# Attention of a four-block layer rebuilt on row-tiled products, with part of the scaling of queries and keys on GpSimd

## The chip, the cores and the metric

The kernel runs on the 8 cores of one Trainium2 chip. Each core works alone on 4 of the 32 samples, and no core waits for another. The metric is the device time of the slowest core, in microseconds (us), as the median of several runs; lower is better.

## The reference, cut to what matters

x is 32 samples of 128 tokens by 128 features. Four blocks follow one another, each added to x. The second is a transformer block in hyperbolic coordinates (the maps `logmap0` and `expmap0` only rescale rows), the third a low-rank adapter whose factors depend on the sample. The change touches the attention of the second and the weights of the third:

```python
q = _to_heads(plin(xm, w_q, b_q))
k = _to_heads(plin(xm, w_k, b_k))
v = _to_heads(plin(xm, w_v, b_v))
qt, kt, vt = (logmap0(q), logmap0(k), logmap0(v))
scores = jnp.einsum('bhqd,bhkd->bhqk', qt, kt) / math.sqrt(HD)
attn = jax.nn.softmax(scores, axis=-1)
out_h = expmap0(jnp.einsum('bhqk,bhkd->bhqd', attn, vt))
attn_out = plin(_from_heads(out_h), w_o, b_o)
attn_t = g_msa * logmap0(attn_out)
x = mobius_add(residual, expmap0(attn_t))
...
u = jnp.einsum('btd,bdr->btr', x, a2)
mid = jnp.einsum('btd,dl->btl', x, base_down) + jnp.einsum('btr,blr->btl', u, b2)
mid = jax.nn.gelu(mid, approximate=False)
v = jnp.einsum('blr,btl->btr', b1, mid)
out = jnp.einsum('btl,kl->btk', mid, base_up) + jnp.einsum('bkr,btr->btk', a1, v)
```

There are 16 heads of 8 features, so a product of queries and keys contracts over only 8.

## The kernel before

Everything is written by hand, one instruction stream for each engine, with named semaphores between them; each engine runs its stream strictly in the order of the code. G = 4 is the samples of a core, HALF = 2, QUADS = 4 groups of four heads. Tokens lie on the 128 partitions (T = 128), features along a row (D = 128). The helpers `mm` (L1150) and `tp` (L1154) issue every product and every transpose of TensorE (PE), so most PE rows carry one of these two lines. An fp32 product is two MATMUL records, one in F32R is one. `link` waits for a small VectorE (DVE) operation before the next one reads its result.

The stages on a core: mixing and layer norm, the projection to queries, keys and values (`heads`, L823), the norms of all heads (`head_norms`, `head_clips`), then attention. `scaled(b)` (L850) multiplies the queries and keys of sample b by their clipped factors. To keep fp32 accuracy with F32R products, each scaled value is then split into a high and a low part: `high_part` on ScalarE (ACT, L513) or a cast on DVE (L921), `low_part` on DVE (L906) or GpSimd (POOL, L383). Eight transposes (`split_columns`) bring a sample's doubled queries and keys into two PSUM banks. `queries_to_diagonal` (ACT, L529) and `to_columns` (DVE, L862) copy queries, 32 rows at a time, into the block diagonal of `q_diag`, whose other blocks were zeroed once; `keys` (L534) copies the keys. `scores(u)` is one 128x512 F32R product for four heads, `exps(u)` (L519) one 128x512 exponential, `weigh(u)` four products with 9 columns each (8 features and the row sum). u runs over 16 (4 samples, 4 quads), with three PSUM banks for scores and four tiles of `probs`.

The output side of a sample: `outputs_out` (L868) copies the weighted values out of PSUM, `output_rows` transposes them back (4 transposes into ROWS_BANK), `normalised` (L873, L874) divides by the row sums, `output_columns` transposes again, `normalised_columns` (L879) copies, `output` multiplies by w_o, `output_biased` (L883) adds the bias, `output_gated` (L890) applies the gate, `output_dot` (L895) and `output_squares` (ACT, L538 to L540) form sums. Columns and products of the samples lie in banks of their own (`ATT_BANKS`); ROWS_BANK is free again once `normalised` has read it. After that `moebius("mb1", ...)` (L956 to L995) is a chain of some 45 small DVE operations on 128x4 tiles which ends with the factors `near` and `far`.

Beside that chain the adapter's weights are made: `wdu` products of the low-rank factors on PE (tile `lowT`, rows 32b to 32b+7 for sample b), a copy out of PSUM on ACT (L591), the base matrices added on POOL (`wuT` at L421, `wd` at L427), a product `wuw` of `wuT` on PE and its copy on ACT (L610). `keep_warm` issues products on a zero block of `q_diag` whose results nobody reads.

## Time and profile before

| | us |
|---|---|
| median of 3 runs (97.31 to 98.4) | 97.46 |
| span of the profiled execution, slowest core (core 0) | 94.3 |
| spans of the eight cores | 91.0 to 94.3 |
| busy PE / DVE / ACT / POOL on core 0 | 79.0 / 71.2 / 48.1 / 34.2 |

The span runs from the first to the last instruction of a core. The total time of the profiled execution itself is not among the figures, only its span; the median of the runs lies 97.46 - 94.3 = 3.2 us above it, for what precedes the first instruction and follows the last. All positions below are us from the start of core 0's span. Attention takes the stretch from about 30 to 57.8, `moebius` from 57.8 to 66.

### The profile page before, as it was taken

What the parts mean: (1) busy time and instruction counts of PE and PEld (TensorE: products, weight loads), DVE (VectorE), ACT (ScalarE), POOL (GpSimd) and SP (SyncE); (2) the same over time, 40 slices, a digit from 0 to 9 for tenths busy, and PEclk for the clock granted to TensorE, in tenths of its full rate; (3) what the DMA queues carried; (4) which work ended last, traced back from release to release, by engine and by line L of the source; (5) the groups of instructions that cost most, each with busy time, mean ns of one, the idle gap of its engine ahead of it and who ended that gap; (6) DMA issues with size and microseconds to landing.
All of it is one profiled execution on the core that took longest, in us unless ns stands there. A gap on an engine that the chain in (4) does not pass through costs nothing. (4 is left out here: it accounts for less than half of the span.)

```text
span 94.3 us, 1773 instructions; the slowest of 8 cores (91.0 to 94.3 us)
## 1 busy us (share of the span) xinstructions
PE 79.0 (84%) x524; PEld 59.9 (63%) x524; DVE 71.2 (75%) x326; ACT 48.1 (51%) x133; POOL 34.2 (36%) x80
## 2 busy tenths in 40 slices
PE   3986399999999957699999789991399789989790
PEld 3986288999535545264654567770189689678580
DVE  0599813741998599978666687998989799988980
ACT  5001018327054999979797463400843546967340
POOL 3286299802100400139950000392068037500500
PEclk9999755555899999999999999999957958999999
DMA  2977849950000061000000000000000000000003
GB/s 37 144 242 175 276 78 283 375 243 17 0 7 0 2 193 57 28 10 0 3 0 0 7 0 0 3 0 0 0 0 0 0 7 0 0 3 0 0 0 111
DMA packets 2299, 5.43 MB, mean 58 GB/s; under 512 B 313, under 2 KB 1474, under 8 KB 2162
## 3 DMA queue, kind: packets, MB, share of 16 engines
q1 hardware_dynamic: 2146, 5.19, 19.2%
q10 hardware_dynamic: 144, 0.13, 0.4%
q8 instruction: 4, 0.07, 0.3%
q14 instruction: 5, 0.04, 0.1%
HBM read 4.99 MB, written 0.33 MB: 56 GB/s over the span
## 5 line engine op out<-in xcount | busy, mean ns | idle before, releaser
L1150 PE MATMUL psum<-q_diag 128*128 128x512 f32 x37 | 10.9, 416 | 0.0
L1150 PE MATMUL psum<-q_diag,kT 128*128 128x512 f32 x16 | 7.5, 479 | 2.5 <-ACT q_diag L529 1.8
L519 ACT ACTIVATE probs<-psum 128x512 f32<-128x512 f32 x16 | 8.9, 600 | 1.2 <-PE psum L1150 1.2
L1150 PE MATMUL psum<-ident 128*128 128x128 f32 x32 | 7.3, 401 | 1.5 <-POOL ident L333 1.5
L474 ACT ACTIVATE stats<-stats 128x4 f32<-128x4 f32 (+1 forms) x9 | 1.9, 206 | 12.1 <-DVE stats L728 7.1
L1150 PEld LDWEIGHTS psum<-q_diag 128*128 128x128 f32 x37 | 6.4, 190 | 2.1 <-issue 0.8
L1150 PEld LDWEIGHTS psum<-ident 128*128 128x128 f32 x32 | 6.4, 296 | 1.5 <-POOL ident L333 1.5
L1150 PE MATMUL psum<-probs,vx 128*9 128x128 f32 x128 | 6.3, 275 | 0.0
L862 DVE CAST q_diag<-psum 32x512 fp32r<-32x512 f32 x8 | 5.4, 680 | 0.8 <-PE psum L1154 0.7
L1150 PEld LDWEIGHTS psum<-q_diag,kT 128*128 128x128 f32 x16 | 3.1, 195 | 4.2 <-DVE q_diag L862 3.1
L421 POOL TENSOR_TENSOR wuT<-wud_raw,late_sb 128x512 f32<-128x512 f32 x1 | 1.3, 1290 | 11.9 <-ACT wud_raw L591 11.9
L1154 PE MATMUL psum<-ident,xn 128*128 128x128 f32 x8 | 2.4, 390 | 3.6 <-DVE xn L1017 3.6
L1150 PE MATMUL psum<-f_sb 128*128 128x257 f32 x8 | 4.0, 655 | 1.6 <-DMA f_sb<-in_f 1.6
L529 ACT ACTIVATE q_diag<-psum 32x512 fp32r<-32x512 f32 x8 | 4.7, 588 | 0.7 <-PE psum L1154 0.6
L1154 PEld LDWEIGHTS psum<-ident,xn 128*128 128x128 f32 x8 | 1.5, 190 | 4.4 <-issue 3.7
L1154 PE MATMUL psum<-ident,split 128*128 128x128 f32 x32 | 4.3, 276 | 0.0
L1150 PEld LDWEIGHTS psum<-probs,vx 128*9 128x9 f32 x128 | 2.0, 88 | 3.6 <-ACT probs L519 2.1
L596 ACT ACTIVATE xy<-qkv,stats 128x128 f32<-128x128 f32 x4 | 1.3, 391 | 5.7 <-DVE stats L993 5.7
L1154 PEld LDWEIGHTS psum<-ident,split 128*128 128x128 f32 x32 | 3.6, 141 | 0.7 <-issue 0.4
L868 DVE COPY oT<-psum 128x512 f32<-128x512 f32 x4 | 2.7, 686 | 1.7 <-PE psum L1150 1.7
L388 POOL TENSOR_TENSOR vx<-qkv,hn 128x128 f32<-128x128 f32 x4 | 1.6, 409 | 5.8 <-DVE hn L842 5.8
L1150 PEld LDWEIGHTS psum<-f_sb 128*128 128x128 f32 x8 | 2.4, 330 | 2.0 <-DMA f_sb<-in_f 1.7
(324 smaller groups left out, 235.0 us busy)
## 6 DMA issues: line engine op xcount, KB each, us to landing
w_sb<-in_w SPq DMA_DIRECT2D x1, 2048.0 KB, 16.9
f_sb<-in_f SPq DMA_DIRECT2D x1, 514.0 KB, 7.6
gates<-gates_dram SPq DMA_DIRECT2D x1, 512.0 KB, 4.3
wada_sb<-in_w_ada SPq DMA_DIRECT2D x1, 384.0 KB, 5.5
late_sb<-in_late SPq DMA_DIRECT2D x1, 320.0 KB, 9.9
x_sb<-in_x SPq DMA_DIRECT2D x1, 256.0 KB, 2.8
wqkv<-in_w_qkv SPq DMA_DIRECT2D x1, 192.0 KB, 6.0
bqkv<-in_b_qkv SPq DMA_DIRECT2D x1, 192.0 KB, 6.2
```

What stands on the lines that cost most here:

```text
L388: P.tensor_tensor(vx[:, b, :, 0:HD], qkv[:, b, 2 * D:3 * D].rearrange("t (h d) -> t h d", d=HD), clip.unsqueeze(2).broadcast_to([T, HEADS, ...
L421: P.tensor_tensor(wuT[:, :, :], wud_raw[:, :, 1, :], base_up_sb.unsqueeze(1).broadcast_to([D, G, D]), ALU.add).then_inc(sem("wuT_ready"), 1)
L474: link(A.activation(out_ap, v, ACT.Ln, scale=1 / squared))
L519: A.activation(probs[:, u % PROBS, :, :].rearrange("t j q -> t (j q)"), bank(S_BANKS[u % len(S_BANKS)]), ACT.Exp, scale=SCORE_SCALE).then_ ...
L529: A.activation(q_diag[rows, b % 2, :, j, :], psum[rows, Q_BANK, :].rearrange("p (a t) -> p a t", a=QUADS), ACT.Copy)\
L596: A.activation(x2_part[:, b, :], x1c[:, b, :], ACT.Copy, scale=S("near", b)).then_inc(sem("x2_part"), 1)
L862: V.tensor_copy(q_diag[rows, b % 2, :, j, :], psum[rows, Q_BANK, :].rearrange("p (a t) -> p a t", a=QUADS))\
L868: V.tensor_copy(oT[:, b % 2, :, :].rearrange("p a t -> p (a t)"), bank(OT_BANKS[b % 2])).then_inc(sem("oT_ready"), 1)
L1150: return nc.tensor.matmul(out_ap, lhsT, rhs, start=start, stop=stop)
L1154: return nc.tensor.transpose(out_ap, in_ap, ident[0:n, 0:n])
```

## The change

Queries and keys are no longer split and doubled. Two plain fp32 transposes bring a sample's queries and keys (128 features each) into columns, the keys of samples 1 to 3 and the queries into the same bank. One DVE product with a 0/1 mask makes the diagonal of all queries (`queries`), and the scores of four heads are an fp32 product over 32 rows, so that the four quads of a sample use four different groups of 32 rows of the array. `exps` covers two quads (128x1024) at once. `weigh` writes 32 rows for a pair of heads, with the second head accumulated on the first, so that the weighted values of a sample fill 256 columns and need two transposes back, not four. The rows, the columns and the output of samples 0 to 2 now all lie in one bank (ROWS_BANK), the bias is added by a product over one row, and `output_rows(b)` waits for `o_read`, which `output_squares(b - 1)` on ACT posts. `keep_warm` reads a tile `zeros`. The adapter's base matrices are added by PE, in a 128x256 product with the identity, and the two POOL additions are gone. The scaling of samples 0 and 1 stays on DVE, that of samples 2 and 3 moves to POOL.

```diff
+        Q_BANK, K_BANKS, S_BANKS, OT_BANKS, ROWS_BANK, LAST_BANK = 6, (7, 6, 6, 6), (4, 2), (0, 1), 7, 6
...
+        ON, OUT = cols_of(2 * T, D), cols_of(3 * T, D)
+
+        def last_or(b, cols):
+            return bank(ROWS_BANK if b < G - 1 else LAST_BANK, cols=cols)
...
+        def k_columns(b):
+            return bank(K_BANKS[b], cols=cols_of(T, T))
...
+            def scaled(b):
+                clip = hn[:, b // HALF, 5, 0:NH].rearrange("t (g n) -> t g n", g=HALF)[:, b % HALF, 0:2 * HEADS]
+                P.tensor_tensor(qk[:, b, :].rearrange("t (n d) -> t n d", d=HD), qkv[:, b, 0:2 * D].rearrange("t (n d) -> t n d", d=HD),
+                                clip.unsqueeze(2).broadcast_to([T, 2 * HEADS, HD]), ALU.mult).then_inc(sem("qk_scaled_pool"), 1)
 
             for half in range(2):
                 pool.wait_ge(sem("clips_ready"), half + 1)
+                if half == 1:
+                    for b in range(HALF, G):
+                        scaled(b)
                 for b in range(half * HALF, (half + 1) * HALF):
-                    if b == G - 1:
-                        low_part(b)
                     values(b)
...
-            pool.wait_ge(sem("wud_raw"), 1)
-            pool.wait_ge(sem("late_in"), 16)
-            P.tensor_tensor(wuT[:, :, :], wud_raw[:, :, 1, :], base_up_sb.unsqueeze(1).broadcast_to([D, G, D]), ALU.add).then_inc(sem("wuT_ready"), 1)
...
-            P.tensor_tensor(wd[:, :, :], wud_raw[:, :, 0, :], base_down_sb.unsqueeze(1).broadcast_to([D, G, D]), ALU.add).then_inc(sem("wd_ready"), 1)
...
-            def exps(u):
+            def exps(b, p):
...
-                A.activation(probs[:, u % PROBS, :, :].rearrange("t j q -> t (j q)"), bank(S_BANKS[u % len(S_BANKS)]), ACT.Exp,
+                A.activation(probs[:, u % PROBS, :, :, :].rearrange("t a j q -> t (a j q)"),
+                             psum[:, S_BANKS[p]:S_BANKS[p] + 2, :].rearrange("t k n -> t (k n)"), ACT.Exp,
                              scale=SCORE_SCALE).then_inc(sem("exp_done"), 1)
 
...
+            def keys(b):
...
+                    act.wait_ge(sem("gate_rows"), 1)
+                else:
+                    act.wait_ge(sem("q_diag"), b + 1)
                 if b >= 2:
-                    act.wait_ge(sem("scores_done"), 4 * (b - 1))
...
+                    act.wait_ge(sem("scores_done"), 2 * (b - 1))
+                A.activation(kT[:, b % 2, :], k_columns(b), ACT.Copy).then_inc(sem("kT_ready"), 1)
...
             def output_squares(b):
-                act.wait_ge(sem("ob_ready"), b + 1)
-                A.activation(junk_act[:, 0, b, :], ob[:, b, :], ACT.Square, accum_out=S("osq", b))
                 act.wait_ge(sem("gated1_ready"), b + 1)
+                A.activation(junk_act[:, 0, b, :], last_or(b, OUT), ACT.Square, accum_out=S("osq", b)).then_inc(sem("o_read"), 1)
                 A.activation(junk_act[:, 1, b, :], gated1[:, b, :], ACT.Square, accum_out=S("gsq", b)).then_inc(sem("o_squares"), 1)
...
             for b in range(G):
-                for a in range(QUADS):
-                    exps(b * QUADS + a)
...
+                exps(b, 0)
+                if b + 1 < G:
+                    keys(b + 1)
+                exps(b, 1)
+                if b == 0:
+                    act.wait_ge(sem("shift_summed"), 1)
+                    A.activation(shift_sums[:, :, :].rearrange("t n g -> t (n g)"), bank(SUMS_BANK, cols=slice(0, NV * G)), ACT.Copy)\
+                        .then_inc(sem("shift_sums"), 1)
+                if b >= 2:
+                    output_squares(b - 2)
+            output_squares(G - 2)
...
+            def queries(b):
+                dve.wait_ge(sem("qk_columns"), b + 1)
                 if b >= 2:
-                    dve.wait_ge(sem("scores_done"), 4 * (b - 1))
...
+                V.tensor_tensor(q_diag[:, b % 2, :, :], bank(Q_BANK, cols=slice(0, T)).unsqueeze(1).broadcast_to([128, 4, T]),
+                                mask4[:, :].unsqueeze(2).broadcast_to([128, 4, T]), ALU.mult).then_inc(sem("q_diag"), 1)
...
+            def output_gated(b):
                 dve.wait_ge(sem("o_done"), b + 1)
-                V.tensor_tensor(ob[:, b, :], bank(ATT_BANKS[b], cols=cols_of(D, D)), bo_sb[:, :], ALU.add).then_inc(sem("ob_ready"), 1)
-
-            def output_gated(b):
...
             def keep_warm(k, n):
 
                 for _ in range(n):
-                    mm(bank(k), q_diag[:, 0, 0, 0, :], q_diag[:, 0, 0, :, :].rearrange("p j t -> p (j t)"))
+                    mm(bank(k), zeros[:, 0, :], zeros[:, 1:5, :].rearrange("p j t -> p (j t)"))
...
+            def head_columns(b):
+
+                if b < HALF:
+                    pe.wait_ge(sem("qk_scaled"), b + 1)
+                else:
+                    pe.wait_ge(sem("qk_scaled_pool"), b + 1 - HALF)
                 if b == 0:
                     pe.wait_ge(sem("gate_rows"), 1)
                 else:
-                    pe.wait_ge(sem("q_diag_dve"), 2 * b)
...
+                    pe.wait_ge(sem("q_diag"), b)
                     pe.wait_ge(sem("kT_ready"), b)
...
+                tp(bank(Q_BANK, cols=slice(0, T)), qk[:, b, 0:D])
+                tp(k_columns(b), qk[:, b, D:2 * D]).then_inc(sem("qk_columns"), 1)
+
+            def scores(b, p):
+                if p == 0:
+                    pe.wait_ge(sem("q_diag"), b + 1)
                     pe.wait_ge(sem("kT_ready"), b + 1)
...
                 else:
-                    pe.wait_ge(sem("exp_done"), u - len(S_BANKS) + 1)
-                mm(bank(S_BANKS[u % len(S_BANKS)]), kT[:, b % 2, a, :], q_diag[:, b % 2, a, :, :].rearrange("p j t -> p (j t)"))\
-                    .then_inc(sem("scores_done"), 1)
-
-            def weigh(u):
-                b, a = u // QUADS, u % QUADS
+                    pe.wait_ge(sem("exp_done"), 2 * (b - 1) + p + 1)
+                for a in (2 * p, 2 * p + 1):
+                    rows = slice(32 * a, 32 * a + 32)
+                    last = mm(bank(S_BANKS[p] + a % 2), kT[rows, b % 2, :], q_diag[rows, b % 2, :, :].rearrange("p j t -> p (j t)"))
+                last.then_inc(sem("scores_done"), 1)
+
+            def weigh(b, p):
...
+                for n in range(2):
+                    for j in range(4):
+                        h = 2 * (4 * p + j) + n
+                        start = (1 - n) * (HD + 1)
+                        last = mm(psum[32 * j:32 * j + 32, OT_LAST_BANK if u == 2 * G - 1 else OT_BANKS[b % 2], p * T:(p + 1) * T], vx[:, b, h, start:start + 32],
+                                  probs[:, u % PROBS, h // 4 % 2, h % 4, :], n == 0, n == 1)
                 last.then_inc(sem("pv_done"), 1)
...
+                pe.wait_ge(sem("oT_ready"), b + 1 if b < G - 1 else G + 1)
                 if b >= 1:
-                    pe.wait_ge(sem("on_ready"), b)
+                    pe.wait_ge(sem("o_read"), b)
                 else:
                     pe.wait_ge(sem("shift_sums"), 1)
-                for a in range(QUADS):
...
             def output(b):
                 if b == 0:
                     pe.wait_ge(sem("late_in"), 16)
+                    pe.wait_ge(sem("bo_in"), 16)
                 pe.wait_ge(sem("onT_ready"), b + 1)
-                mm(bank(ATT_BANKS[b], cols=cols_of(D, D)), onT[:, b, :], wo_sb).then_inc(sem("o_done"), 1)
...
+                mm(bank(ROWS_BANK, cols=OUT), ones[0:1, :], bo_sb[0:1, :], True, False)
+                mm(bank(ROWS_BANK, cols=OUT), onT[:, b, :], wo_sb, False, True).then_inc(sem("o_done"), 1)
+
+            keep_warm(S_BANKS[0], 2)
+            head_columns(0)
+            scores(0, 0)
+            scores(0, 1)
+            head_columns(1)
+            weigh(0, 0)
+
+            pe.wait_ge(sem("shift_prods"), 1)
+            pe.wait_ge(sem("low_rows"), 2)
+            mm(bank(SUMS_BANK, cols=slice(0, NV * G)), ones[:, :], shift_prods[:, :, :].rearrange("d n g -> d (n g)"))\
+                .then_inc(sem("shift_summed"), 1)
+            for b in range(1, G):
+                scores(b, 0)
+                scores(b, 1)
+                if b >= 2:
+                    output_columns(b - 2)
+                weigh(b - 1, 1)
+                if b >= 2:
+                    output(b - 2)
+                if b + 1 < G:
+                    head_columns(b + 1)
+                weigh(b, 0)
+                output_rows(b - 1)
+            weigh(G - 1, 1)
             output_columns(G - 2)
+            output(G - 2)
             output_rows(G - 1)
-            output(G - 2)
+            mm(bank(LAST_BANK, cols=OUT), ones[0:1, :], bo_sb[0:1, :], True, False)
+            keep_warm(S_BANKS[0], 2)
             output_columns(G - 1)
-
-            pe.wait_ge(sem("bo_in"), 16)
-            mm(bank(ROWS_BANK, cols=ROWS), ident[:, :], bo_sb[:, :], True, False)
-            keep_warm(S_BANKS[0], 2)
             pe.wait_ge(sem("onT_ready"), G)
-            mm(bank(ROWS_BANK, cols=ROWS), onT[:, G - 1, :], wo_sb, False, True).then_inc(sem("o_done"), 1)
+            mm(bank(LAST_BANK, cols=OUT), onT[:, G - 1, :], wo_sb, False, True).then_inc(sem("o_done"), 1)
...
             for b in range(G):
                 rows = slice(b * PAD, b * PAD + RANK)
-                mm(bank(WDU_BANKS[b], cols=slice(D, 2 * D)), lowT[rows, 0, :], lowT[rows, 1, :])
-                last = mm(bank(WDU_BANKS[b], cols=slice(0, D)), lowT[rows, 2, :], lowT[rows, 3, :])
-                if b == 1:
-                    keep_warm(S_BANKS[2], 4)
+                at, n = WDU_BANK + b, 0
+                mm(bank(at, cols=cols_of(n, 2 * D)), ident[:, :], late_sb[:, LATE["base_down"].start:LATE["base_up"].stop], True, False)
+                mm(bank(at, cols=cols_of(n + D, D)), lowT[rows, 0, :], lowT[rows, 1, :], False, False)
+                last = mm(bank(at, cols=cols_of(n, D)), lowT[rows, 2, :], lowT[rows, 3, :], False, True)
             last.then_inc(sem("wdu_done"), 1)
-            keep_warm(WARM_BANKS[3], 10)
-
-
-            pe.wait_ge(sem("wuT_ready"), 1)
+            keep_warm(WARM_BANKS[3], 4)
+
+
+            pe.wait_ge(sem("wud_ready"), 1)
             pe.wait_ge(sem("we_plus"), 1)
-            for b in range(G):
-                last = mm(by_sample(WUW_BANK)[:, b, :], wuT[:, b, :], we_plus[:, :])
+            pe.wait_ge(sem("o_squares"), G)
+            for b in range(G):
+                last = mm(by_sample(WUW_BANK)[:, b, :], wud[:, b, 1, :], we_plus[:, :])
             last.then_inc(sem("wuw_done"), 1)
             keep_warm(WARM_BANKS[0], 5)
```

Where the streams differ, in rows as the program issues them (a row is an instruction or a run of equal ones; line numbers are those of the version itself). The first place is PE in attention, from the scores of sample 2 to those of sample 3. `ident,split`, `ident,qk`, `ident,oT` and `ident,on` are transposes, `q_diag,kT` scores, `probs,vx` weighted values, `late_sb,onT` the product with w_o, `bo_sb,ones` the bias. Before:

```order
L1150 MATMUL psum<-q_diag,kT 128x512 [waits kT_ready,exp_done,q_diag_act,q_diag_dve]
L1150 MATMUL psum<-probs,vx 9x128 [waits exp_done]
...
L1154 MATMUL psum<-ident,split 128x128 [waits kT_ready,lo_ready,q_diag_act,q_diag_dve]
...
L1150 MATMUL psum<-probs,vx 9x128 [waits oT_ready,v_ready,exp_done]
...
L1154 MATMUL psum<-ident,on 128x128 [waits oT_ready,on_ready]
...
L1154 MATMUL psum<-ident,oT 128x128 [waits on_ready,oT_ready]
L1154 MATMUL psum<-ident,oT 128x128 x3
L1150 MATMUL psum<-late_sb,onT 128x128 [waits onT_ready,late_in]
```

Now:

```order
L1111 MATMUL psum<-q_diag,kT 128x512 [waits exp_done,kT_ready,q_diag]
L1111 MATMUL psum<-q_diag,kT 128x512
L1111 MATMUL psum<-q_diag,kT 128x512 [waits exp_done]
...
L1115 MATMUL psum<-ident,on 128x128 [waits on_ready]
L1111 MATMUL psum<-probs,vx 32x128 [waits exp_done]
...
L1111 MATMUL psum<-bo_sb,ones 128x128 [waits onT_ready,bo_in,late_in]
L1111 MATMUL psum<-late_sb,onT 128x128
L1115 MATMUL psum<-ident,qk 128x128 [waits kT_ready,q_diag,qk_scaled_pool]
...
L1115 MATMUL psum<-ident,oT 128x128 [waits o_read,oT_ready]
```

The product with w_o has moved ahead of the transposes of the next sample's queries and keys, and the transposes back wait for `o_read`.

The second place is DVE, from the diagonal of sample 2's queries to that of sample 3 (`oT` is a copy of weighted values, `on` the normalised rows). Before:

```order
L862 CAST q_diag<-psum 32x4x128
L868 COPY oT<-psum 128x512
L862 CAST q_diag<-psum 32x4x128
L873 RECIPROCAL rden<-psum 128x16
L874 TENSOR_TENSOR on<-psum,rden 128x128
L868 COPY oT<-psum 128x512
L862 CAST q_diag<-psum 32x4x128 x2
```

Now:

```order
L844 TENSOR_TENSOR q_diag<-psum,mask 128x512
L859 RECIPROCAL rden<-psum 128x16
L860 TENSOR_TENSOR on<-psum,rden 128x128
L865 COPY onT<-psum 128x128
L869 SCALAR_TENSOR_TENSOR gated,stats<-psum,gates 128x128
L852 COPY oT<-psum 128x256
L844 TENSOR_TENSOR q_diag<-psum,mask 128x512
```

The gate of sample 0, and with it the whole of its output side, now stands ahead of the queries of sample 3.

The third place is ACT, around the exponentials of sample 2 (`kT` is the copy of the keys, `junk_act` the squares of an output). Before:

```order
L519 ACTIVATE probs<-psum 128x512 [waits pv_done,scores_done] x4
L529 ACTIVATE q_diag<-psum 32x4x128 [waits scores_done,q_columns] x2
L534 ACTIVATE kT<-psum 128x512 [waits k_columns]
L519 ACTIVATE probs<-psum 128x512 [waits pv_done,scores_done] x6
L538 ACTIVATE junk_act,stats<-ob 128x128 [waits ob_ready]
L540 ACTIVATE junk_act,stats<-gated 128x128 [waits gated1_ready]
```

Now:

```order
L513 ACTIVATE probs<-psum 128x1024 [waits pv_done,scores_done]
L525 ACTIVATE kT<-psum 128x128 [waits scores_done,q_diag,qk_columns]
L513 ACTIVATE probs<-psum 128x1024 [waits pv_done,scores_done]
L529 ACTIVATE junk_act,stats<-psum 128x128 [waits gated1_ready]
L530 ACTIVATE junk_act,stats<-gated 128x128
L513 ACTIVATE probs<-psum 128x1024 [waits pv_done,scores_done] x2
```

The squares of sample 0, which post `o_read`, stand behind the second exponential of sample 2 and ahead of those of sample 3.

## Rows read from the trace of the kernel before

**Rows 1.** The page, part 1: busy time, share of span, instructions.

```profile
PE 79.0 (84%) x524; PEld 59.9 (63%) x524; DVE 71.2 (75%) x326; ACT 48.1 (51%) x133; POOL 34.2 (36%) x80
```

**Rows 2.** A window: length, busy PE, PEld, DVE, ACT, POOL (instructions), clock, DMA.

```profile
40.40:45.00 4.60, 4.60 (x58) 2.69 (x50) 3.57 (x10) 4.02 (x10) 3.23 (x7) 1.00 0.02 5
```

**Rows 3.** Timeline of PE: start, length, line, tiles, shape, count.

```profile
28.89 0.59 PE L1150 MATMUL psum<-rowb,ones 1*4 1x256 f32 x2
29.41 0.59 PE L1150 MATMUL psum<-wada_sb,early_sb 128*4 128x256 f32 x2
...
31.25 1.06 PE L1150 MATMUL psum<-w_sb,hT 128*32 128x512 f32 x8
32.24 0.96 PE L1150 MATMUL psum<-q_diag 128*128 128x512 f32 x3
...
52.59 0.62 PE L1150 MATMUL psum<-probs,vx 128*9 128x128 f32 x16
53.15 0.49 PE L1150 MATMUL psum<-late_sb,onT 128*128 128x128 f32 x2
...
55.55 0.33 PE L1154 MATMUL psum<-ident,on 128*128 128x128 f32 x1 [0.26 <-DVE on L874]
...
56.41 0.39 PE L1150 MATMUL psum<-late_sb,onT 128*128 128x128 f32 x2
56.73 0.72 PE L1150 MATMUL psum<-lowT 8*128 8x128 f32 x8
57.38 1.19 PE L1150 MATMUL psum<-q_diag 128*128 128x512 f32 x4
...
61.73 1.16 PE L1150 MATMUL psum<-we_plus,wuT 128*128 128x128 f32 x8
```

**Rows 4.** Timeline of DVE, same columns.

```profile
35.12 0.25 DVE L831 TENSOR_REDUCE hn<-hn 128x6 f32<-128x96 f32 x1
...
37.40 0.26 DVE L842 SCALAR_TENSOR_TENSOR hn<-hn 128x96 f32<-128x96 f32 x1
...
54.91 0.26 DVE L873 RECIPROCAL rden<-psum 128x16 f32<-128x16 f32 x1
55.20 0.29 DVE L874 TENSOR_TENSOR on<-psum,rden 128x128 f32<-128x128 f32 x1
...
56.84 0.29 DVE L890 SCALAR_TENSOR_TENSOR gated<-psum,gates 128x128 f32<-128x128 f32 x1 [0.40 <-PE psum L1150]
...
57.79 0.17 DVE L958 TENSOR_SCALAR stats<-stats 128x8 f32<-128x8 f32 x1
```

**Rows 5.** Groups of DVE, shapes apart: busy us, mean ns, idle before.

```profile
L868 DVE COPY oT<-psum 128x512 f32<-128x512 f32 x4 | 2.7, 686 | 1.7 <-PE psum L1150 1.7
L879 DVE COPY onT<-psum 128x128 f32<-128x128 f32 x4 | 1.2, 289 | 0.0
```

**Rows 6.** Timeline of ACT.

```profile
57.34 0.19 ACT L586 ACTIVATION_READ_ACCUMULATOR junk_act<-psum 128x1 f32 x1
...
59.28 1.03 ACT L591 ACTIVATE wud_raw<-psum 128x1024 f32<-128x1024 f32 x1 [0.83 <-PE psum L1150]
```

**Rows 7.** Timeline of DVE and POOL in the two chains of small operations.

```profile
60.42 1.28 DVE L977 TENSOR_SCALAR stats<-stats 128x4 f32<-128x4 f32 x1
...
63.23 1.14 DVE L983 SCALAR_TENSOR_TENSOR stats<-stats 128x4 f32<-128x4 f32 x1
...
65.86 0.15 DVE L994 TENSOR_TENSOR stats<-stats 128x4 f32<-128x4 f32 x1
...
86.27 0.16 DVE L983 SCALAR_TENSOR_TENSOR stats<-stats 128x4 f32<-128x4 f32 x1
...
60.38 1.29 POOL L421 TENSOR_TENSOR wuT<-wud_raw,late_sb 128x512 f32<-128x512 f32 x1 [11.91 <-ACT wud_raw L591]
...
63.06 1.28 POOL L427 TENSOR_TENSOR wd<-wud_raw,late_sb 128x512 f32<-128x512 f32 x1
```

**Rows 8.** A group of POOL, shapes apart.

```profile
L383 POOL TENSOR_TENSOR split<-qk,split 128x256 fp32r<-128x256 f32 x2 | 1.4, 734 | 3.5 <-DVE split L921 3.5
```

265 lines of the change are left out of this document (78 added, 187 removed).

## The prediction

> **What bounds the kernel now.** I read the busy times first, then a window inside attention, then the timelines of each engine from there to the end of the stage after it. PE is busy 79.0 of 94.3 us and DVE 71.2 [rows 1], but such shares are means over stages. In the middle of attention PE has no idle time at all: 4.60 us busy of 4.60, at the full clock, against 3.57 on DVE and 4.02 on ACT [rows 2]. That stretch holds about one sample (four score products, 16 weighings, the transposes), so attention goes at PE's pace, some 4.5 us a sample. It ends with a chain through all engines: `on` ready at 55.49, transpose at 55.55, product at 56.41, gate at 56.84, and the first operation of `moebius` at 57.79 [rows 3, 4]. From there DVE alone sets the time. Its operations on 128x4 tiles take 0.16 us, but one takes 1.28 us at 60.42 and one 1.14 us at 63.23, each from the start to the end of a 128x512 addition on POOL (60.38 to 61.67, 63.06 to 64.34) [rows 7]. The later stages are the same code in both versions, and I count them as equal.
>
> **The start.** POOL's larger memset and the two mask reductions lie where their engines wait for data. PE reaches the transposes of sample 0 after the same low-rank products (31.25 to 32.24 [rows 3]) and two warming products, at 32.8. Two transposes take 0.4 us and the masked copy, which I price as the copy of the same size, 0.69 [rows 5] (up to 0.73 more where a POOL scaling [rows 8] holds it up, which a copy out of PSUM has not suffered so far), so DVE is free at 33.9. The chain from the second reduction of the head norms to the clips took 35.12 to 37.66, 2.54 us [rows 4]. It no longer starts at 35.1, so the clips of samples 2 and 3 are ready at 36.5, a gain of 1.15. The two scalings now on POOL take 0.73 each [rows 8] and end by 38.1; their transposes are due at 40.1. They are hidden, with 2 us to spare, and DVE is rid of them and of the splitting.
>
> **Scores and weighings.** An fp32 product with 512 columns has not been seen on 32 rows. The nearest row is the low-rank product, whose four products fill four groups of columns: both passes take 1.06, and the next instruction starts 0.99 after the first [rows 3]. Rows can overlap too: eight 128-column MATMULs on `lowT`, in two groups of 8 rows, take 0.72 us against 1.16 for the eight of `we_plus,wuT` on all rows [rows 3]. So I take 1.06 for a `scores(b, p)` (two groups of rows), and the same for both of a sample where both are ready. The bounds are 0.3 (one of the four F32R products at 57.38 [rows 3]) and 2.0 (no overlap). The Trainium skill's "TensorE: Matmul & The Clock Gate", Part 3, gives 3.07 times for four row tiles at 512 columns, not 4; by that the four products of sample 3 would cost 0.2 us more, once. A weighing now has 16 MATMULs and takes 0.62, with the next start 0.56 on [rows 3]. An exponential over 1024 columns I take as the ACT copy of that size, 1.03 [rows 6]; keys cost 0.29.
>
> PE's own work for a sample is then 2.0 for scores, 1.1 for weighings, 0.8 for five transposes, 0.7 for the output: 4.6, no less than now. But the three engines wait for each other more, since `scores(b, 1)` needs `exps(b - 1, 1)`, which stands behind `keys(b)`, which needs `queries(b)`. Followed through the streams: `queries(1)` ends at 37.2, `keys(1)` 37.5, `exps(0,1)` 38.5, `scores(1,1)` 39.6, `weigh(0,1)` 40.2; transposes of sample 2 at 40.5, `queries(2)` 41.3, `keys(2)` 41.6, `exps(1,1)` 42.5, `scores(2,1)` 43.7.
>
> **The output side.** From here one sample's output gates the next one's scores. The transpose of `on` takes 0.33, its copy 0.29 [rows 3, 5]. The product alone takes 0.49 [rows 3]; with the bias ahead of it I take 0.90. The bias is a product over one row with 128 columns: between 0.2 (pure streaming) and 0.52 (the start-to-start of the next row's pair, which has 256 columns [rows 3]), and I take 0.41. The skill's "TensorEngine Tiling (Array Packing)", Key Properties, says that a change of tiling mode drains the engine; by it the bias pays that twice, without it the sum loses 0.2 for each output on the path, 0.6 in all. The trace has 0.65 for the `lowT` group until the next start at 57.38 [rows 3], which agrees with a drain.
>
> So sample 0: output done 45.3, gate 45.6, `oT` of sample 1 (256 columns, 0.42) 46.0, `queries(3)` 46.6, `keys(3)` 46.9, `exps(2,1)` 47.9, and only then the squares that free the bank (0.40 from gate to accumulator, 57.13 to 57.53 [rows 4, 6]), so `output_rows(1)` starts at 48.2. For 2.2 us PE has had nothing but a weighing.
>
> Then a loop through one bank: rows 0.40, reciprocal and product 0.58 [rows 4], transpose 0.33, copy 0.29, bias and product 0.90, gate 0.30, squares 0.40, and seven hand-overs of 0.04 to 0.06 (55.49 to 55.55, 56.80 to 56.84 [rows 3, 4]): 3.5 us. From `output_rows(1)` to (2) the scores of sample 3, a weighing, `output_dot(1)` and `outputs_out(2)` stand in between: 4.15. From (2) to (3) 3.5. From (3) to the first operation of `moebius`: 0.44 + 0.58, a wait for two warming products 0.3, transpose and copy 0.6, product 0.55, and 0.95 as now (56.84 to 57.79 [rows 4]): 3.45. Sum: 48.2 + 4.15 + 3.5 + 3.45 = 59.3, against 57.8 now. Attention ends 1.5 us later, although it starts its scores 2 us earlier.
>
> **What `moebius` gives back.** Without the two POOL additions the two operations fall back from 1.28 and 1.14 to some 0.16 each (its second run has 0.16 for L983 [rows 7]): 1.12 + 0.98 = 2.1 us. The subtractions of `gated1c` stay on POOL and now run earlier in the chain, at the same cost. On PE the adapter's weights cost more: four times 0.52 for the identity product (the pair `wada_sb,early_sb` at 29.41 has these 256 columns) and 0.65 for `lowT`, 4.7 us from 58.2 to 62.9. ACT's copy ends at 64.0, the `wuw` product at 65.2 (1.16 as at 61.73 [rows 3]), its copy at 65.8. `near` then stands at 66.0 + 1.5 - 2.1 = 65.4 (now 65.86 + 0.15 [rows 7]). ACT runs in order, so its `x2_part` starts 0.3 us late; the first reader comes 0.9 us after `near`, so this costs nothing, and 0.8 us more would begin to show.
>
> **Sum.** +1.5 - 2.1 = -0.6 in a span of 94.3, so 93.7; with the 3.2 around it 96.9, to be held against the median 97.46.
>
> **Rivals.**
> - The hand-overs and changes of shape cost less than I charge. The bias without drain gives 0.6; if `gated1c` no longer meets the operations that it holds up today, 0.7 more can go (POOL frees DVE four times, once for each subtraction). 96.9 - 1.3 = 95.6. For it: most lengths are modelled ends. Against: the `lowT` group shows the change of shape. Chance 0.32.
> - The bank loop decides, and PE's clock falls in its gaps. The loop leaves PE with little to do from 52 to 58. A stretch at 1.2 GHz in place of 2.4 doubles the two passes of a sample's scores (+1.0) and adds some 0.15, half a transpose of 0.33, to each of six steps (+0.9). 96.9 + 1.9 = 98.8. It decides once one such stretch falls into attention. For it: the gap of 2.2 us before `output_rows(1)`. Against: the granted clock is 1.00 in attention now [rows 2], and the warming products stay. Chance 0.15.
> - Groups of rows do not overlap at 512 columns: +0.95 for `scores(1,1)`, +0.95 for `scores(2,1)`, +2.6 for the four of sample 3, 101.4. Against: the `lowT` rows. Chance 0.07.
> - The change does not do what it says: POOL's scaling comes late for `queries(2)`, by at most one scaling blocked by `queries(1)`, 0.3: 97.2. Chance 0.03.
>
> **How the numbers follow.** My forecast, 96.9, has 0.43; its own range, from a hand-over's 0.02 either way in some 35 of them, is 96.2 to 97.6. The range 95.5 to 98.7 takes in the first rival and most of the second, and leaves the row tiles out. About 1% is what a measurement can tell from no change here. Faster by over 1% (under 96.5): the first rival, 0.32. Within 1%: the forecast and the late scaling, 0.46. Slower: the rest, 0.22.
>
> **What would show it.** `output_rows(1)` waiting on ACT's squares for some 2 us near 48; `output_rows` 3.5 to 4.2 us apart; `moebius` starting near 59.3; L938 and L944, today's L977 and L983, at 0.16 us; score groups of 1.06. Wrong if `moebius` starts before 58 or after 61, if its length stays above 7 us, or if a POOL instruction ends a wait of PE.

## The result: 11% slower, and the profile after

The changed kernel took 108.62 us (median of 4 runs, 106.93 to 111.27) against 97.79 for the kernel before beside it: a ratio of 1.111, interval 1.084 to 1.137. Ratios, here and below, are taken from the executions in which neither die of four cores lags behind the other, so they differ a little from the quotients of the medians beside them. The forecast was 96.9 with a range up to 98.7, and faster or equal had 0.78 of the chance. It was wrong by 11.7 us.

The page of the slowest core, 5 (busy time, granted clock in 40 slices, chain that ended last):

```profile
span 107.3 us, 1679 instructions; the slowest of 8 cores (97.1 to 107.3 us)
...
PE 91.3 (85%) x510; PEld 64.5 (60%) x510; DVE 60.5 (56%) x310; ACT 40.1 (37%) x113; POOL 30.8 (29%) x79
...
PEclk9997559669999855555555555555558985589999
...
PE 57%; DVE 21%; DMA 9%; issue 6%; SPq 3%; ACT 3%; DVEq 0%
```

DVE fell from 71.2 to 60.5 us of work, which is what the change was meant to do. PE rose from 79.0 [rows 1] to 91.3 with 14 instructions fewer. The third line says why: a row of 5s, half clock, over 16 slices of 2.7 us, where attention and `moebius` run. Cores differ:

```profile
core 1: 97.1 us, clock 0.877
...
core 5: 107.3 us, clock 0.714
```

Windows of core 5, three, and of core 1, two (us, busy PE, PEld, DVE, ACT, POOL, granted clock, DMA):

```profile
35.00:40.00 5.00, 4.59 (x42) 2.10 (x42) 0.87 (x2) 2.29 (x4) 4.66 (x12) 0.68 0.05 15
40.00:45.00 5.00, 5.00 (x36) 2.18 (x28) 1.66 (x4) 1.55 (x3) 2.19 (x4) 0.50 0.01 3
70.00:75.00 5.00, 5.00 (x15) 3.19 (x14) 3.78 (x35) 0.00 (x0) 0.00 (x0) 0.50 0.01 2
...
45.00:50.00 5.00, 3.83 (x48) 2.11 (x49) 1.78 (x8) 3.42 (x11) 0.00 (x0) 1.00 0.01 2
55.00:60.00 5.00, 4.62 (x13) 2.89 (x13) 3.56 (x26) 0.79 (x4) 1.47 (x4) 0.50 0.00 0
```

[Rows 2] had 1.00 in such a window. By the record of the granted clock, TensorE went from 2.4 to 1.2 GHz near 36 us on cores 0, 2, 5 and 6, at 45 to 49 on 3, 4 and 7, and at 55 on core 1. On cores 0 and 5 it stayed down for 44 us, although PE was idle for only 3.2 of them (busy 5.00 of 5.00 in the second and third line).

So core 1 shows what the forecast spoke of, attention at the full clock. PE there:

```profile
31.23 1.24 PE L1111 MATMUL psum<-q_diag,kT 32*128 32x512 f32 x8 [0.78 <-DVE q_diag L844]
...
33.48 0.64 PE L1111 MATMUL psum<-probs,vx 128*32 128x128 f32 x16 [0.65 <-ACT probs L513]
...
34.85 1.99 PE L1111 MATMUL psum<-q_diag,kT 32*128 32x512 f32 x8 [0.40 <-DVE q_diag L844]
...
45.68 0.41 PE L1115 MATMUL psum<-ident,oT 128*128 128x128 f32 x2 [2.16 <-ACT junk_act L529]
46.02 1.14 PE L1111 MATMUL psum<-q_diag,kT 32*128 32x512 f32 x8
...
49.89 0.44 PE L1115 MATMUL psum<-ident,oT 128*128 128x128 f32 x2 [0.49 <-DVE oT L852]
...
53.50 0.41 PE L1115 MATMUL psum<-ident,oT 128*128 128x128 f32 x2 [0.88 <-ACT junk_act L529]
...
56.17 1.06 PE L1111 MATMUL psum<-late_sb,ident 128*128 128x256 f32 x2
57.16 1.22 PE L1111 MATMUL psum<-lowT 8*128 8x128 f32 x4
...
65.21 2.07 PE L1111 MATMUL psum<-zeros 128*128 128x512 f32 x4
67.09 1.74 PE L1111 MATMUL psum<-we_plus,wud 128*128 128x128 f32 x8
```

The first three rows hold the waits at the start of attention, 0.78, 0.65 and 0.40 us, and all eight cores have them. The wait of 2.16 us for ACT's squares before `output_rows(1)` and the loop (45.68, 49.89, 53.50) are the forecast's. Then the adapter's weights run at half clock from 56.17 to 65.21, 9.0 us where I had 4.7. DVE and ACT of core 1 behind them:

```profile
57.37 0.17 DVE L919 TENSOR_SCALAR stats<-stats 128x8 f32<-128x8 f32 x1
...
60.67 0.16 DVE L938 TENSOR_SCALAR stats<-stats 128x4 f32<-128x4 f32 x1
...
63.18 0.16 DVE L954 TENSOR_TENSOR stats<-stats 128x4 f32<-128x4 f32 x1
...
69.78 0.35 DVE L978 SCALAR_TENSOR_TENSOR xn<-qkv,stats,xy 128x128 f32<-128x128 f32 x1 [5.45 <-ACT xy L582]
...
65.32 1.02 ACT L575 ACTIVATE wud<-psum 128x1024 f32<-128x1024 f32 x1 [7.29 <-PE psum L1111]
68.86 0.60 ACT L578 ACTIVATE wuw<-psum 128x512 f32<-128x512 f32 x1 [2.52 <-PE psum L1111]
69.35 1.27 ACT L582 ACTIVATE xy<-qkv,stats 128x128 f32<-128x128 f32 x4
```

`moebius` is as short as forecast (57.37 to `near` at 63.18; L938 0.16 where [rows 7] had 1.28), but its result waits 5.45 us: `x2_part` (L582) stands on ACT behind the copy of `wuw`, and that behind PE's 9 us.

I cut every trace at four instructions of DVE, first scaling of `qk` (L837), first operation of `moebius` (L919), `near` (L954) and first `x2c` (L978), and at its end. Medians of the eight cores, us:

| kernel | to `moebius` | to `near` | to `x2c` | to the end |
|---|---|---|---|---|
| before | 27.30 | 7.98 | 1.07 | 27.55 |
| changed | 34.64 | 5.81 | 6.76 | 27.42 |
| changed, clock held (e13 below) | 29.17 | 5.81 | 1.30 | 27.50 |

Attention lost 7.3 and the wait for `x2_part` 5.7, `moebius` gave back 2.2. By core, the first column of the changed kernel runs from 29.24 (core 1) to 38.14 (cores 0 and 5). The cuts leave out how late a core starts: the first scaling stands at 27.3 to 31.5 us in this trace and at 27.5 to 30.4 in that of before, and the slowest core is often a late one.

### The profile page after: what moved, and what is told of

It reads as the page before. It is cut to its first block, busy times and chain, and to the rows that moved or that the text cites. A ratio compares the mean times of both kernels' runs of the same rounds, so it can differ in the third digit from the quotient of the medians.

```text
span 107.3 us, 1679 instructions; the slowest of 8 cores (97.1 to 107.3 us)
## 1 busy us (share of the span) xinstructions
PE 91.3 (85%) x510; PEld 64.5 (60%) x510; DVE 60.5 (56%) x310; ACT 40.1 (37%) x113; POOL 30.8 (29%) x79
## 4 chain that ended last, share of the span: by engine, by line
PE 57%; DVE 21%; DMA 9%; issue 6%; SPq 3%; ACT 3%; DVEq 0%
PE psum L1111 51%; DMA f_sb<-in_f 9%; PE psum L1115 7%; SPq L292 3%; DVE f L1050 1%; DVE stats L669 1%; ACT probs L513 1%; DVE stats L670 1%; DVE stats L668 1%; DVE stats L736 1%; DVE x_sb L1105 1%; ACT junk_act L529 1%; DVE on L1081 1%; DVE q_diag L844 1%; DVE stats L748 1%
## 5 line engine op out<-in xcount | busy, mean ns | idle before, releaser
L1111 PE MATMUL psum<-zeros 128*128 128x512 f32 x25 | 10.0, 531 | 0.0
L513 ACT ACTIVATE probs<-psum 128x1024 f32<-128x1024 f32 x8 | 8.1, 1022 | 5.2 <-PE psum L1111 5.1
L1111 PE MATMUL psum<-q_diag,kT 32*128 32x512 f32 x32 | 8.8, 987 | 1.2 <-DVE q_diag L844 1.2
L1111 PE MATMUL psum<-probs,vx 128*32 128x128 f32 x128 | 8.2, 404 | 0.6 <-ACT probs L513 0.6
L1111 PEld LDWEIGHTS psum<-probs,vx 128*32 128x32 f32 x128 | 4.6, 153 | 4.3 <-ACT probs L513 2.4
L1111 PEld LDWEIGHTS psum<-zeros 128*128 128x128 f32 x25 | 5.5, 248 | 2.2 <-issue 1.3
L1111 PEld LDWEIGHTS psum<-lowT 8*128 8x128 f32 x16 | 3.7, 318 | 2.6 <-issue 2.6
L1111 PE MATMUL psum<-lowT 8*128 8x128 f32 x16 | 4.9, 456 | 0.0
L1111 PE MATMUL psum<-late_sb,ident 128*128 128x256 f32 x8 | 4.7, 694 | 0.0
L978 DVE SCALAR_TENSOR_TENSOR xn<-qkv,stats,xy 128x128 f32<-128x128 f32 x4 | 1.3, 347 | 5.7 <-ACT xy L582 5.6
L1111 PEld LDWEIGHTS psum<-q_diag,kT 32*128 32x128 f32 x32 | 2.8, 261 | 2.7 <-DVE q_diag L844 1.5
```

The lines of the kernel that those rows point to most:

```text
L513: A.activation(probs[:, u % PROBS, :, :, :].rearrange("t a j q -> t (a j q)"), psum[:, S_BANKS[p]:S_BANKS[p] + 2, :].rearrange("t k n -> t ...
L978: V.scalar_tensor_tensor(x2c[:, b, :], gated1c[:, b, :], S("far", b), x2_part[:, b, :], ALU.mult, ALU.add)\
L1111: return nc.tensor.matmul(out_ap, lhsT, rhs, start=start, stop=stop)
```

## The experiments

Ratios are to the kernel before, measured beside each run, with 95% intervals.

**Filling the waits of PE.** 19 warming products in the places where PE waits:

```
                 if b >= 1:
+                    keep_warm(OT_BANKS[b % 2], (0, 7, 2, 3)[b])
                     pe.wait_ge(sem("o_read"), b)
...
             head_columns(0)
+            keep_warm(S_BANKS[0], 2)
             scores(0, 0)
             scores(0, 1)
             head_columns(1)
+            pe.wait_ge(sem("b1_rows"), 1)
+            pe.wait_ge(sem("gram_shift"), 1)
+            keep_warm(OT_BANKS[1], 2)
             weigh(0, 0)
...
+            keep_warm(OT_BANKS[1], 1)
             for b in range(1, G):
                 scores(b, 0)
...
             output_columns(G - 2)
+            keep_warm(OT_BANKS[(G - 2) % 2], 1)
             output(G - 2)
...
             output_columns(G - 1)
+            keep_warm(S_BANKS[0], 1)
```

The two waits stood ahead of `weigh(1, 0)` before; they move up because the warming products write the bank that is being read out there.

> The changed kernel with 19 more warming products (128x512 on zeros, 0.29 us each at full clock) in the waits that the trace shows for PE in attention: 2 before the first scores, 2 before the first weighing, 1 before scores(1, 0), 7, 2 and 3 before the transposes of output_rows(1), (2), (3), 1 before each of the last two outputs. Theory A (idle time of PE lets the clock fall, and all that is lost hangs on the clock): granted clock 1.00 from 30 us to the start of moebius on most cores, score group of four products at 2.0 us, adapter weights 4.7 us instead of 9.0, no wait of VectorE for x2_part; 97 us, between 95.5 and 99. Theory B (the loss is in the order of waits through one bank, the clock is a bystander): 108 to 110, as PE has more to do. Theory C (the products on few rows and few columns let the clock fall, busy or not): clock still at half during the scores of samples 1 to 3, 105 us or more.

98.52 us, ratio 1.029 (1.015 to 1.043), in the range of theory A. From the start of attention on, no core's clock fell before 58.6 us. Eight of the eleven points of the loss hang on the clock; theory B (waits alone) is out, and theory C in the form that it has here, since the scores ran at the full clock. PE of core 0:

```profile
47.59 1.88 PE L1111 MATMUL psum<-zeros 128*128 128x512 f32 x7
49.71 0.44 PE L1115 MATMUL psum<-ident,oT 128*128 128x128 f32 x2 [0.24 <-ACT junk_act L529]
...
53.95 0.73 PE L1111 MATMUL psum<-zeros 128*128 128x512 f32 x2 [0.49 <-DVE oT L852]
54.52 0.38 PE L1115 MATMUL psum<-ident,oT 128*128 128x128 f32 x2
```

The seven cover the long wait. The two at 53.95 stand behind the wait for `oT`, not in it, and delay the transposes by 0.57: my placing.

**The part in the title.**

```
-                if half == 1:
-                    for b in range(HALF, G):
-                        scaled(b)
...
             queries(1)
+            for b in range(HALF, G):
+                scaled(b)
...
+                pe.wait_ge(sem("qk_scaled"), b + 1)
```

> The changed kernel with the scaling of the queries and keys of samples 2 and 3 back on VectorE, behind queries(1). All theories: VectorE had 3.2 us of waiting behind queries(1) on the core with the full clock, and a scaling takes 0.5 us there, so the place of the scaling costs nothing: 108.6, within 2 (the time scatters by that much between executions). If the scalings on GpSimd were what is late, it falls by more than 2.

106.96 us, ratio 1.116 (1.109 to 1.122), the changed kernel's own 1.111 within its interval. The three cores that kept the full clock longest took 41.63 to 41.64 us from the first scaling to the first `x2c`, core 1 of the changed kernel 41.64. The scaling's place costs or gives nothing that shows.

**Base of the adapter's weights on GpSimd, as before.**

```
-                mm(bank(at, cols=cols_of(n, 2 * D)), ident[:, :], late_sb[:, LATE["base_down"].start:LATE["base_up"].stop], True, False)
...
+            P.tensor_tensor(wuT[:, :, :], wud_raw[:, :, 1, :], base_up_sb.unsqueeze(1).broadcast_to([D, G, D]), ALU.add).then_inc(sem("wuT_ready"), 1)
...
+            P.tensor_tensor(wd[:, :, :], wud_raw[:, :, 0, :], base_down_sb.unsqueeze(1).broadcast_to([D, G, D]), ALU.add).then_inc(sem("wd_ready"), 1)
```

> The changed kernel with the base of the adapter's weights added on GpSimd as before (two 128x512 additions, no identity products on PE); attention is untouched. Theory A: the clock in attention is as low as in the changed kernel; the four identity products (1.15 us each at half clock, 4.6) go from PE, a GpSimd addition of 1.3 comes between ACT's copy and the wuw products, and the two operations of VectorE that waited for GpSimd are back at 1.1 to 1.3 (+2.1). From near on VectorE has less to wait: 4.6 - 1.3 = 3.3 us less, so 105.3. If nothing hung on these products, 108.6 + 2.1 = 110.7.

104.79 us, ratio 1.078 (1.059 to 1.097): 3.3 points, as expected. Medians by stage: 34.44, 7.92, 1.06. The wait for `x2_part` is gone and `moebius` has its 2.1 us back. PE of core 0, still at half clock, showed more:

```profile
65.60 1.26 PE L1118 MATMUL psum<-lowT 8*128 8x128 f32 x16
```

All 16 products of `lowT` in 1.2 us. In the changed kernel four of them, between identity products, take 1.15.

**ACT's order.** `wuw`'s copy behind `x2_part`:

```
-            act.wait_ge(sem("wuw_done"), 1)
-            A.activation(wuw[:, :, :], by_sample(WUW_BANK), ACT.Copy).then_inc(sem("wuw_ready"), 1)
...
                 A.activation(x2_part[:, b, :], x1c[:, b, :], ACT.Copy, scale=S("near", b)).then_inc(sem("x2_part"), 1)
+            act.wait_ge(sem("wuw_done"), 1)
+            A.activation(wuw[:, :, :], by_sample(WUW_BANK), ACT.Copy).then_inc(sem("wuw_ready"), 1)
```

> The changed kernel with ACT's copy of wuw moved behind the four x2_part. VectorE no longer waits 5.5 us for x2_part, but the transposes of x2c stand on PE behind the wuw products and five warming ones, which end only as late as before. Theory: first x2c 5 us earlier, first transpose of it only at the end of PE's queue, gain 0 to 1.5 us: 107 to 108.6. If ACT's order alone was the cause of the wait: 5 us less, 103.5.

106.9 us, ratio 1.113 (1.102 to 1.124): no gain that shows. `x2c` came 3.3 us earlier (3.49 behind `near`), the stage behind it took 29.0 in place of 27.4. Of core 0, DVE and PE:

```profile
75.45 0.35 DVE L978 SCALAR_TENSOR_TENSOR xn<-qkv,stats,xy 128x128 f32<-128x128 f32 x1 [2.36 <-ACT xy L580]
...
77.43 2.48 PE L1111 MATMUL psum<-zeros 128*128 128x512 f32 x5
79.71 0.75 PE L1115 MATMUL psum<-ident,xn 128*128 128x128 f32 x4
```

The first reader was ready at 75.8; PE came to it at 79.7. The queue on PE is the bound, ACT's order only where it showed.

**PE's order in the adapter's weights.**

```
             for b in range(G):
+                mm(bank(WDU_BANK + b, cols=slice(0, 2 * D)), ident[:, :], late_sb[:, LATE["base_down"].start:LATE["base_up"].stop], True, False)
+            for b in range(G):
                 rows = slice(b * PAD, b * PAD + RANK)
                 at, n = WDU_BANK + b, 0
-                mm(bank(at, cols=cols_of(n, 2 * D)), ident[:, :], late_sb[:, LATE["base_down"].start:LATE["base_up"].stop], True, False)
                 mm(bank(at, cols=cols_of(n + D, D)), lowT[rows, 0, :], lowT[rows, 1, :], False, False)
```

> The changed kernel with the adapter's weights in another order on PE: the four identity products first, then the 16 MATMULs of lowT together, in place of four times one and the other. In the run with GpSimd's additions the 16 of lowT alone took 1.2 us at half clock, and in the changed kernel eight alternating groups take 1.15 us each, 9.2 in all. Theory (each change between all rows and groups of 8 rows empties the array, so four groups of lowT cannot run beside each other): 4 x 1.15 + 1.2 = 5.8 us in place of 9.2, VectorE's wait for x2_part 3.4 us shorter, 105.2 where the changed kernel has 108.6 (about 0.97 of it, so 1.08 of before). Rival (the products wait for their data or weights, the order is nothing): 9.2 us, 1.11 of before.

102.5 us, ratio 1.057 (1.032 to 1.082): half of the loss gone, more than the 1.08 that I expected, though the interval reaches it. Medians by stage: 34.77, 5.81, 1.07 and 27.78, so attention is as slow as before the edit and the whole wait for `x2_part` is gone. PE of core 1, the first row mostly at half clock:

```profile
65.42 2.63 PE L1111 MATMUL psum<-late_sb,ident 128*128 128x256 f32 x8
67.98 0.75 PE L1111 MATMUL psum<-lowT 8*128 8x128 f32 x16
```

3.2 us in place of 9.0. Two things came together: the groups of 8 rows run beside each other again, and the clock came back at 58 to 67 us, where in the changed kernel it stayed down to 80 on three cores. At the full clock the pieces are 5.0 us alternating and 2.5 grouped (e13, e14). The Trainium skill, "TensorEngine Tiling (Array Packing)", Key Properties, says that changing the tiling mode drains the engine; the traces agree (5.0 against 2.5 us), and the overlap of the row groups goes with it. Not separated from this: in the grouped order each product of `lowT` also comes later behind the identity product that it is added to.

**What lets the clock fall: idle time or few rows.** The 19 products again, on 32 of the 128 rows (the last of them into another bank):

```
+            def keep_cool(k, n):
+                for _ in range(n):
+                    mm(bank(k), zeros[0:32, 0, :], zeros[0:32, 1:5, :].rearrange("p j t -> p (j t)"))
```

> The first run's kernel, but the 19 added products read 32 of the 128 rows: same places, same 512 columns, same length, so PE is as busy as there. Theory A1 (idle time alone lets the clock fall): full clock in attention and a ratio of 1.03 to before, as in the first run. Theory A2 (what counts is how much of the array works, and products on 32 rows hardly keep the clock up): clock at half in much of attention, ratio 1.09 to 1.12 as in the changed kernel. Theory B as there: no difference from the first run in the waits, since they are the same.

109.54 us beside 97.32 for before (1.126 of it, by the medians), as if nothing had been filled. The clock fell at 34 to 37 us on four cores, at 45 to 56 on the others. Core 0:

```profile
40.00:45.00 5.00, 5.00 (x52) 3.06 (x50) 1.73 (x7) 1.98 (x3) 0.63 (x1) 1.00 0.01 3
45.00:50.00 5.00, 4.76 (x31) 1.98 (x29) 0.84 (x3) 2.49 (x7) 0.00 (x0) 0.53 0.00 2
```

PE is busy 5.00 of 5.00 and the clock falls at once behind it. On the four cores with the early fall PE had waited 0.13 us in all since 28 us; in the first run it waited 0.5 us (0.32 and 0.18) up to the same place and the clock held. A1, idle time alone, is out; a product on 32 rows does not do what one on 128 does. Is it then the score products themselves? Three kernels, each with a stream ahead of sample 1's scores in the first run's kernel; in the order of the expectations below:

```
+            for _ in range(24):
+                for a in range(2):
+                    rows = slice(32 * a, 32 * a + 32)
+                    mm(bank(S_BANKS[0] + a), kT[rows, 0, :], q_diag[rows, 0, :, :].rearrange("p j t -> p (j t)"))
```

```
+            keep_cool(OT_BANKS[1], 60)
```

```
+            for _ in range(20):
+                for n in range(2):
+                    for j in range(4):
...
+                        mm(psum[32 * j:32 * j + 32, OT_BANKS[0], 0:T], vx[:, 0, h, start:start + 32], probs[:, 0, h // 4 % 2, h % 4, :], n == 0, n == 1)
```

> The first run's kernel with 24 repeats of the pair of score products of sample 0 (32 rows each, 512 columns, fp32) ahead of the scores of sample 1: at full clock some 12 to 14 us in which PE is never idle and computes nothing but score products; the output stays the same. Theory A1 (idle time alone): clock 1.00 throughout the stream, span 12 to 14 us over the first run's 95.9. Theory A2 (few rows): the clock falls within the stream although PE is never idle, stays down to its end, and the stream takes up to 24 us; span 112 or more.

> The first run's kernel with 60 products on 32 of the 128 rows (512 columns, zeros, 0.28 us each at full clock) in one stream ahead of the scores of sample 1, where the score stream stood: 17 us in which PE is never idle. Theory D (what lets the clock fall is little work of the array, whether PE waits or works on few rows; a pair of score products on 64 rows was enough): the clock falls within the stream on every core and stays down to its end, the stream takes up to 34 us, span above 115. Theory A1 (idle time alone; the narrow fill of the run before failed for another reason): clock 1.00 throughout, 17 us over the first run, span 113.

> The same place with 20 repeats of the first weighing of sample 0 (8 products in fp32, 128 rows, 32 of the 128 columns of the array each, four side by side): some 11 to 12 us. Theory D: four groups of 32 columns beside each other on all rows use the whole array, so the clock stays at full level and the span is 107. If the weighings are what counts as little work, the clock falls in the stream and the span is 112 to 119.

Each stream in the timeline of PE and, under it, windows of the same core: score products (core 4), products on 32 rows (core 3), weighings (core 5).

```profile
35.94 21.73 PE L1111 MATMUL psum<-q_diag,kT 32*128 32x512 f32 x104
```

```profile
45.00:50.00 5.00, 5.00 (x26) 2.30 (x24) 0.00 (x0) 0.00 (x0) 0.00 (x0) 1.00 0.00 0
```

```profile
36.95 22.04 PE L1111 MATMUL psum<-zeros 128*128 128x512 f32 x60
```

```profile
40.00:45.00 5.00, 5.00 (x17) 3.94 (x16) 0.00 (x0) 0.00 (x0) 3.30 (x7) 0.69 0.02 5
45.00:50.00 5.00, 5.00 (x13) 3.77 (x13) 0.00 (x0) 0.00 (x0) 0.00 (x0) 0.50 0.00 0
```

```profile
36.28 8.94 PE L1111 MATMUL psum<-probs,vx 128*32 128x128 f32 x320
```

```profile
40.00:45.00 5.00, 5.00 (x192) 4.95 (x184) 0.00 (x0) 0.00 (x0) 2.27 (x4) 1.00 0.03 8
```

(The second stream's row carries the name of its first product, a warming one.) The spans were 115.5, 118.6 and 101.2. In the stream on 32 rows the clock fell on all eight cores, at 36 to 42 us, 3.7 to 4.9 us behind its start and with no idle time in it, and came back only when scores and weighings had run again, 3.5 to 9.6 us behind its end. Score pairs, two groups of 32 rows side by side, and weighings kept it full on all eight. So the products on few rows that the changed kernel itself issues in attention are not shown to be part of the cause there; its waits are. My lengths were off: a pair of score products takes 0.83 us, not 0.5, a weighing 0.44. What stays open: the pairs are fp32 on real data, the 32-row stream is fp32r on zeros. Zeros alone are not it, since the 128-row products on zeros hold the clock.

The Trainium skill, "TensorE: Matmul & The Clock Gate", Part 1, says that the gate follows how busy PE has recently been and that full rate has to be earned. The runs agree for waits; for a stream on 32 rows they do not (busy 5.00 of 5.00, clock 0.50), and the measurement decides.

**Which wait counts.** The first 5 products alone, and the 7 before `output_rows(1)` alone:

> The changed kernel with the first 5 of the 19 warming products only (2 before the first scores, 2 before the first weighing, 1 before scores(1, 0)). Theory D: no core's clock falls before 40 us, where three to four cores did in the changed kernel; they all fall after the wait of 2.2 us before output_rows(1), near 45 to 55. Ratio to before 1.06 to 1.09, as the core that fell last in the changed kernel (97.1 us, 4.4 over its own time before) is then the rule.

> The changed kernel with the 7 warming products before output_rows(1) only. Theory D: some cores still fall near 36, after the waits of 0.8, 0.65 and 0.4 us at the start of attention; their clock comes back in or behind the 7 products or not at all, the others hold it to about 55. Ratio to before 1.05 to 1.10: the slowest core sets it, and one early fall is enough. If the wait of 2.2 us is the whole cause, 1.03.

The first five come with the two waits shown above. Both 1.092 (1.060 to 1.125 and 1.045 to 1.140). With the first five no clock fell before 45 us; all eight fell at 45.1 to 47.6, behind the wait of 2.2 us. With the seven, four cores fell at 36 to 38, the others at 52 to 55. So the short waits at the start are enough for a fall without the long one, and the long one without them. With the seven, the cores with an early fall took 44.6 to 44.8 us from the first scaling to the first `x2c`, the others 43.1 to 43.6; that one early fall sets the time of the whole is not shown, as the core that ends second, at 101.3 us beside 101.6, fell late.

**Together, and the forecast under its own condition.** Warming with the grouped weights and ACT's order (e6, and the same kernel again as e14), warming alone with the misplaced products put right (e13), and the changed kernel itself. The placing in e6, e13 and e14:

```
                 weigh(b, 0)
+                if b == G - 1:
+                    keep_warm(S_BANKS[0], 1)
                 output_rows(b - 1)
```

> Three things together: the warming products of the first run, of which those before output_rows(2) are one in place of two and stand ahead of the wait for oT, where PE is idle (there they cost 0.57 us on the path); the grouped adapter's weights; wuw's copy behind x2_part. Theory: the clock stays at full level up to the first x2c; 0.5 us less than the first run in attention and 0.3 less at x2_part, so a ratio to before 0.01 lower than that of the first run: 1.02, by the trace alone (from the first scaling to the first x2c 36.0 us where before has 36.45) 0.995. If the clock is what counts and the rest hidden, the first run's 1.03 again.

> The changed kernel with 18 warming products, those before output_rows(2) one in place of two and ahead of the wait for oT; the adapter's weights and ACT's order are as in the changed kernel. This is the forecast's own condition, the clock held. By the forecast: 0.6 us under before, 0.994. By the first run's trace (moebius starts 2.3 us later from the first scaling on, 0.6 of it the misplaced products, and is 2.3 shorter, x2_part 0.3 late): 0.4 under, 0.996. If the first run's ratio of 1.03 is no scatter of the start and something behind the first x2c grew: 1.02 to 1.03.

> The version with the warming products, the grouped adapter's weights and wuw's copy behind x2_part, measured again with more rounds, since its interval of 0.958 to 1.022 leaves open whether it beats before. By the trace (36.0 from the first scaling to the first x2c, then as long as before or 0.5 longer): 0.99 to 1.00, and no more than 0.005 under the version without the grouping, as PE's products there were hidden up to 0.3 us once the clock holds.

> The changed kernel itself, beside the two others on one chip: 1.10 to 1.12 of before again, and what the warming products are worth is read as the difference, 10 to 11% of the time of before.

| run | us | before | ratio |
|---|---|---|---|
| e6 | 96.10 | 97.32 | 0.990 (0.958 to 1.022) |
| e13 | 97.21 | 96.91 | 1.009 (1.001 to 1.017) |
| e14 | 96.68 | 96.91 | 1.000 (0.989 to 1.011) |
| e15, changed | 109.99 | 96.91 | 1.120 (one execution), 1.135 of the medians |

e13, core 0 of DVE:

```profile
29.17 0.76 DVE L837 TENSOR_TENSOR qk<-qkv,hn 128x256 f32<-128x256 f32 x2
...
58.35 0.17 DVE L919 TENSOR_SCALAR stats<-stats 128x8 f32<-128x8 f32 x1
...
64.16 0.16 DVE L954 TENSOR_TENSOR stats<-stats 128x4 f32<-128x4 f32 x1
65.45 0.35 DVE L978 SCALAR_TENSOR_TENSOR xn<-qkv,stats,xy 128x128 f32<-128x128 f32 x1 [0.15 <-ACT xy L582]
```

Attention takes 29.2 us, `moebius` 5.8. On three cores the clock fell at 60 us, in the alternating weights, where PE is never idle but half of it works on 8 rows; there `x2c` came 3.4 to 3.8 us behind `near` in place of 1.30. That this is the 0.9% is not shown: the slowest core of the trace (core 5, 95.9 us) had 1.29 there and was late from the start, with its first scaling at 32.2 us.

e14 removes this and is not faster than before. It is 0.9% under e13, where I had expected 0.5% at most, but the two intervals overlap, and it differs in ACT's order too. Its medians are 29.13, 5.82, 1.07 and then 28.92 in place of 27.5. PE of core 0 and, under it, a window of core 4:

```profile
60.96 1.39 PE L1111 MATMUL psum<-zeros 128*128 128x512 f32 x5
64.83 0.58 PE L1115 MATMUL psum<-ident,xn 128*128 128x128 f32 x2 [2.48 <-DVE xn L978]
```

```profile
70.00:75.00 5.00, 4.89 (x23) 4.49 (x23) 3.48 (x23) 1.08 (x4) 1.45 (x5) 0.50 0.00 0
```

The time won on PE became a wait of 2.48 us, where e13 has 0.31, and the clock fell behind it. The kernel before has such a wait in the same place, and a longer one (its core 0):

```profile
67.34 0.58 PE L1154 MATMUL psum<-ident,xn 128*128 128x128 f32 x2 [3.29 <-DVE xn L1017]
```

Its clock falls there too, but for 3.4 or 6.8 us at a time, not for 13.7 as on five cores of e14; why it stays down longer in e14 is open. I tried to fill the wait:

```
-            keep_warm(WARM_BANKS[0], 5)
+            keep_warm(WARM_BANKS[0], 12)
```

> The version with the warming products and the grouped adapter's weights, with 12 in place of 5 warming products behind the wuw products. In its trace PE was idle for 2.5 us there, the clock fell 2 us later on all eight cores, for 13.7 us on five of them, and the stage from the first x2c to the end took 28.9 us (median) in place of 27.5. Theory D: with the gap filled (7 x 0.29 = 2.0 of 2.5 us) that stage takes 27.5 again, 1.4 us less, and the ratio to before is 0.985 to 0.995 in place of 1.000. If the clock there falls for another reason (VectorE-bound stages behind leave PE with too little anyway), 1.00 again.

96.19 us against 97.64: ratio 0.983 (0.974 to 0.991), so faster than before by 1 to 3%. The clock held to 68.8 us or later on every core (e14: 64.2), and the last stage took 28.3 (median), not the 27.5 I had expected: the fall comes later and is shorter, not gone. The ratio says more than the stages do. From the first scaling to the end the cores of this trace take 64.3 us (median), those of before 63.9, and the kernel of e14 had 27.85 in its last stage in e6's trace, so that the gain by the fill is not shown there. The mean span of all cores over all executions, which a single late core moves less, is 0.995 of before in e16, 0.998 in e6 and e14, 1.007 in e13 and 1.119 in e15. That warming wins back the loss is sure; that the rebuilt kernel then beats the old one is a matter of half a per cent.

## Why the forecast was wrong, step by step

- **The times of the start, the scalings on POOL, scores and weighings: right.** `output_rows(1)` starts 17.5 us behind the first scaling on core 1 (e13: 17.9), forecast 17.8 (48.2 - 30.4). Two groups of scores take 1.99 together, forecast 1.06 each, and 1.14 with both ready. Row groups overlap, so the rival of 101.4 was rightly small. The two POOL scalings take 1.22 together, the transposes of sample 2 do not wait for them.
- **The wait of 2.2 us: right** (2.16). **The loop:** 4.21 and 3.61 on core 1, 4.25, 3.51 and 3.49 in e13; forecast 4.15, 3.5 and 3.45. Attention ends 1.9 us later than before with the clock held, forecast 1.5.
- **`moebius`: right** (-2.17; forecast -2.1).
- **The adapter's weights, "this costs nothing": missed.** They take 5.0 us with the clock held, not 4.7, which shows as 0.23 us at `x2c`. I had written that 0.8 more would begin to show, and did not ask what could make it 4 more. At half clock it is 9.0, and 5.7 us show.
- **The step that failed: the clock.** I took attention at the full clock because it had 1.00 before [rows 2] and because "the warming products stay". But [rows 2] is PE without a gap on products of 128 rows, and the change replaces just that stream: waits of 0.8, 0.65, 0.4 and 2.2 us and products on 32 rows and on one. The runs show the waits as the cause: with them filled the clock holds. The largest of them stands in my own text. Nor do the warming products all stay: of 14 beside the adapter's weights 4 are left. The rival had the right mechanism, and three sizes wrong: it let the clock fall only in the bank loop from 52 on (four cores fell near 36), for one stretch (it lasted up to 44 us), and it priced attention alone (+1.9; measured +5.5, 34.64 - 29.17), not the weights behind it (+5.5, 6.76 - 1.30). 98.8 should have been some 108, and 0.15 was far too low.
- Under its own condition the sum of -0.6 us reads +0.9 (e13, +0.1 to +1.7% of 96.9), with 18 warming products more and three cores that lose the clock at 60 us. The stage medians alone give +1.87 - 2.17 + 0.23 - 0.05 = -0.1; where the other 1.0 us lies is open.
- The 3.2 us between span and time are too many: in every execution with both on record the time is some 1.8 us above the longest span. 3.2 set the median against the span of one quick execution. The forecast difference does not depend on it.

## What to carry to other kernels

Before pricing a rebuilt stage with durations of the old one, list what PE does in the new one stretch by stretch: waits, and products on few rows. If the old stage held the full clock without a gap, that is no evidence for the new one, and a fallen clock lengthens the PE chain behind it too (the adapter's weights here from 5.0 to 9.0 us). Fill waits of PE with products on all 128 rows, placed ahead of the wait's semaphore and not behind it, and look again after each gain on PE, as freed time is a new wait. Keep products of one shape together.

## What had not been expected of the hardware

- A stream on 32 rows lets the clock fall with PE never idle (60 products, eight cores of eight); fill products on 32 rows are worth nothing (109.5 us, 1.126 of before) where the same number on 128 rows brings the kernel to 98.5 us, 1.029 of before.
- The same kernel loses its clock at 36 us on one core and at 55 us on another, with the same instructions and the same three waits (0.78, 0.64 and 0.40 us) behind it; so from the first scaling to the first `x2c` the cores take 41.6 to 50.7 us.
- Sixteen products on groups of 8 rows take 0.7 us in one run (58.12 to 58.80 in e14) and 2.5 us when four wide products stand between them (four times 0.63, 57.72 to 58.36 in e13).
